# Mamba projections: tangent of u in PSUM, rates in two column tiles, steps in two row tiles, the step's bias as a weight row

**Profiler page.** How to read it: one execution, slowest core, us unless ns; L and a number is a source line. 1 busy time by engine, 2 the same in 40 slices (tenths; PEclk the granted TensorE clock), 3 DMA queues, 4 the chain that set the end, 5 groups by cost and what they waited for, 6 DMA issues and landing times. The chain is left out here.

```text
span 3718.6 us, 71471 instructions
## 1 busy us (share of the span) xinstructions
PE 3242.4 (87%) x20426; PEld 1975.1 (53%) x20426; DVE 2709.5 (73%) x3850; ACT 1902.9 (51%) x3820; POOL 2168.1 (58%) x1311
## 2 busy tenths in 40 slices
PE   8969985888888888888888685999898985999999
PEld 4445543454554454454445474566576864555555
DVE  2459986999999999999999587344454236656565
ACT  2237764666666666666666463444343543334343
POOL 2237776999999999999999553222221112222222
PEclk9979987999999999999999895999898985999999
DMA  2224445666665656666666341100100113333332
GB/s 83 77 98 170 173 169 178 188 191 187 189 190 188 192 190 188 190 188 187 189 190 190 91 108 48 26 25 25 30 26 23 44 50 67 78 71 72 72 71 59
DMA packets 274493, 443.43 MB, mean 119 GB/s; under 512 B 123256, under 2 KB 206568, under 8 KB 266216
## 3 DMA queue, kind: packets, MB, share of 16 engines
q1 hardware_dynamic: 274408, 442.37, 39.7%
HBM read 358.44 MB, written 79.74 MB: 118 GB/s over the span
## 5 line engine op out<-in xcount | busy, mean ns | idle before, releaser
L1137 POOL TENSOR_TENSOR scan.part<-scan.state,scan.bc 128x992 f32<-128x992 f32 x512 | 1156.3, 2299 | 55.3 <-DVE scan.state L1086 27.6
L893 PE MATMUL scan.y_ps<-scan.part,keep.ident 128*128 128x496 f32 x2048 | 987.4, 622 | 65.9 <-POOL scan.part L1137 65.5
L989 ACT ACTIVATE scan.decay_ps<-scan.ins,scan.a_neg 128x494 f32<-128x494 f32 x768 | 513.1, 673 | 450.5 <-DVE scan.state L1086 450.4
L893 PEld LDWEIGHTS scan.y_ps<-scan.part,keep.ident 128*128 128x128 f32 x2048 | 387.3, 203 | 554.1 <-issue 345.3
L1086 DVE TENSOR_TENSOR_SCAN scan.state<-scan.decay_ps,scan.drive 128x496 f32<-128x496 f32 x576 | 645.3, 1164 | 9.0 <-ACT scan.decay_ps L989 9.0
L2572 POOL TENSOR_TENSOR moe2.accT<-moe2.accT,moe2.wy 128x256 f32<-128x256 f32 x217 | 157.1, 724 | 442.0 <-DVE moe2.wy L2539 442.0
L2496 ACT ACTIVATE moe2.hid<-moe2.hid_ps,moe2.b 128x256 f32<-128x256 f32 x496 | 207.8, 470 | 341.9 <-PE moe2.hid_ps L2445 341.9
L2528 DVE TENSOR_SCALAR moe2.hid<-moe2.hid_ps,moe2.b 128x256 f32<-128x256 f32 x496 | 217.2, 479 | 189.6 <-PE moe2.hid_ps L2445 189.5
L1064 DVE TENSOR_TENSOR scan.drive<-scan.dtu_ps,scan.bc 128x992 f32<-128x992 f32 x288 | 334.8, 1163 | 8.1 <-ACT scan.dtu_ps L974 7.9
L938 PEld LDWEIGHTS scan.shared_ps<-scan.diag,scan.dtuT 124*128 124x128 f32 x2048 | 250.6, 193 | 79.0 <-issue 76.9
L2445 PE MATMUL moe2.hid_ps<-moe2.now,moe2.w 64*128 64x256 f32 x1984 | 283.7, 405 | 5.4 <-ACT moe2.now L2509 5.4
(11 more groups left out here) (284 smaller groups left out, 5234.4 us busy)
## 6 DMA issues: line engine op xcount, KB each, us to landing
scan.bc<-rates SPq DMA_DIRECT2D x384, 496.0 KB, 4.4
scan.ins<-spill SPq DMA_DIRECT2D x32, 1488.0 KB, 8.0
spill<-min.kept SPq DMA_DIRECT2D x32, 992.0 KB
scan.bc<-rates SPq DMA_DIRECT2D x128, 248.0 KB, 3.7
moe2.gates<-spread SPq DMA_DIRECT2D x62, 512.0 KB, 6.2
spill<-min.steps SPq DMA_DIRECT2D x32, 496.0 KB
tok.xt<-xT SPq DMA_DIRECT2D x16, 512.0 KB, 4.4
min.x<-turned.normT SPq DMA_DIRECT2D x32, 124.0 KB, 2.4
```

The lines of the kernel that those rows point to most:

```text
L893: last = pe.matmul(y_ps[:, k, 0:PAIR], ident[:, :], part[n % DEPTH][:, k, :], start=False, stop=(n == STATES - 1), skip_group_check=True)
L989: act.activation((kept_decay if n in PE_DRIVES else decay)[k][:, :, 1:L], dt[:, :, 1:L], ACT.Exp, scale=a_neg[:, k, n:n + 1]).then_inc(dec ...
L1137: pool.tensor_tensor(part[n % DEPTH][:, :, :], state[n % DEPTH][:, :, :], over_tiles(bc[n % RING][:, 1, :], KH), ALU.mult).then_inc(parted, 1)
```

**Starting point.**

| what | value |
|---|---|
| median of three runs | 3730.3 us (3727.5 to 3730.33) |
| the profiled execution | 3720.45 us, span 3718.6 us |
| mean granted TensorE clock | 0.914 |
| busy, whole span | PE 87%, DVE 73%, ACT 51%, POOL 58% |
| matmuls of the xs projection, first and last start | 235.3 and 531.8 us |
| additions into steps, first and last start | 268.2 and 560.1 us |

**Computes.**

```python
xz = jnp.einsum('bld,ed->ble', x, in_proj_w)
xs, z = jnp.split(xz, 2, axis=-1)
...
u = _silu(jnp.swapaxes(xc, 1, 2) + conv_b)          # xc: causal convolution of xs, 4 taps
x_dbl = jnp.einsum('ble,fe->blf', u, x_proj_w)
dt_in, Bm, Cm = jnp.split(x_dbl, [DT_RANK, DT_RANK + D_STATE], axis=-1)
dt = jax.nn.softplus(jnp.einsum('blr,er->ble', dt_in, dt_proj_w) + dt_proj_b)
...
y = y * _silu(z)
```

**Patch.** The tangent of u is written to a PSUM bank, tu_ps, with one buffer for both halves, in place of SBUF tiles, and the second tangent waits until the first product has read the bank; ScalarE and VectorE put z's tangent and the gate between the two halves of u. The rates' product becomes two column tiles, one for each sequence, 64 output partitions and 248 columns each; bcs then has the two sequences on top of each other and the rates are stored in four transfers in place of two. The steps' product becomes two row tiles, one for each sequence, in two rounds; its bias is a row of w_dt that meets a row of ones, which the eviction of bcd_ps adds through a per-partition bias. Magnitude and positive part each become one instruction over both halves. w_x, w_dt and the unit row are cleared by VectorE before the weights are loaded.

```diff
--- before.py
+++ after.py
@@ -471,7 +471,7 @@
 U, SZ, DT = range(3)
 
 
-def mamba_in(nc, io, spill, rates, normT):
+def mamba_in(nc, io, spill, rates, normT, ident):
 
 
 
@@ -484,29 +484,32 @@
         taps = sc.sb("taps", [P, CONV, DI])
         w_conv = sc.sb("w_conv", [P, DI, CONV])
         b_conv, half_b = sc.sb("b_conv", [P, KH]), sc.sb("half_b", [P, KH])
-        w_x = sc.sb("w_x", [P, KH, BC + RANK])
+        w_x = sc.sb("w_x", [P, KH, D])
         w_dt = sc.sb("w_dt", [P, DI])
-        b_dt = sc.sb("b_dt", [P, KH])
+        unit_row = sc.sb("unit_row", [P, 1])
         slots, halves = range(SLOTS), range(KH)
         rows = [slice(b * D, (b + 1) * D) for b in range(2)]
         x = [sc.sb(f"x{s}", [P, PAD + L]) for s in slots]
-        conv, tu = ([[sc.sb(f"{n}{s}{k}", [P, 2, L]) for k in halves] for s in slots] for n in ("conv", "tu"))
-        tz = [sc.sb(f"tz{s}", [P, 2, KH, L]) for s in slots]
+        conv = [[sc.sb(f"conv{s}{k}", [P, 2, L]) for k in halves] for s in slots]
+        sz = [sc.sb(f"sz{s}", [P, 2, KH, L]) for s in slots]
         kept = [sc.sb(f"kept{s}", [P, 2, KH, PAIR]) for s in slots]
         steps = [sc.sb(f"steps{s}", [P, KH, PAIR]) for s in slots]
-        bcs = [sc.sb(f"bcs{s}", [BC + RANK, PAIR]) for s in slots]
-        mag, back, lost, pos = (sc.sb(n, [P, KH, PAIR]) for n in ("mag", "back", "lost", "pos"))
+        bcs = [sc.sb(f"bcs{s}", [P, L]) for s in slots]
+        back, lost, pos = (sc.sb(n, [P, KH, PAIR]) for n in ("back", "lost", "pos"))
+        mag = sc.sb("mag", [P, KH, PAIR])
         expo, logs, most = ([sc.sb(f"{n}{s}", [P, KH, PAIR]) for s in slots] for n in ("expo", "logs", "most"))
 
         xs_ps = sc.ctx.enter_context(nc.psum_tensor("min.xs_ps", [P, 2, 512], F32))
         z_ps = sc.ctx.enter_context(nc.psum_tensor("min.z_ps", [P, 2, 512], F32))
-        dt_ps = [sc.bank(f"dt_ps{k}") for k in halves]
-        bcd_ps = sc.bank("bcd_ps")
+        dt_ps = sc.ctx.enter_context(nc.psum_tensor("min.dt_ps", [P, KH, 512], F32))
+        bcd_ps, tu_ps = sc.bank("bcd_ps"), sc.bank("tu_ps")
 
         weights_in, padded, taps_ready = (sc.sem(n) for n in ("weights_in", "padded", "taps_ready"))
         x_in = [sc.sem(f"x_in{s}") for s in slots]
-        seen, xs_done, z_done, tz_ready, conv_ready, tu_ready, u_ready, sz_ready = (
-            sc.sem(n) for n in ("seen", "xs_done", "z_done", "tz_ready", "conv_ready", "tu_ready", "u_ready", "sz_ready"))
+        conv_ready = sc.sem("conv_ready")
+        straight_done = sc.sem("straight_done")
+        seen, xs_done, z_done, sig_ready, tu_ready, u_ready, sz_ready, cleared = (
+            sc.sem(n) for n in ("seen", "xs_done", "z_done", "sig_ready", "tu_ready", "u_ready", "sz_ready", "cleared"))
         bcd_done, bcs_kept = sc.sem("bcd_done"), sc.sem("bcs_kept")
         rates_sent = [sc.sem(f"rates_sent{s}") for s in slots]
         dt_done, mag_ready, expo_ready, back_ready, lost_ready, log_ready, pos_ready, most_ready, dt_ready = (
@@ -546,10 +549,16 @@
                 def store_rates(t, s):
                     n = number(t, s)
                     sp.wait_ge(bcs_kept, n + 1)
-                    for r in range(2):
-                        sp.dma_start(rates[bass.ds(n, 1), :, r:r + 1, :].rearrange("a n x c -> (a n) (x c)"),
-                                     bcs[s][r * STATES:(r + 1) * STATES, :]).then_inc(rates_sent[s], 16)
-
+
+                    sp.sem_inc(seen, 1)
+                    for b in range(2):
+                        for r in range(2):
+                            of = b * D + r * STATES
+                            sp.dma_start(rates[bass.ds(n, 1), :, r:r + 1, b * L:(b + 1) * L]
+                                         .rearrange("a n x c -> (a n) (x c)"),
+                                         bcs[s][of:of + STATES, :]).then_inc(rates_sent[s], 16)
+
+                sp.wait_ge(cleared, 3)
                 for b in range(2):
                     sp.dma_start(w_in[rows[b], :], io["in_w"]).then_inc(weights_in, 16)
                 sp.dma_start(w_conv[:, :, :].rearrange("p d j -> p (d j)"),
@@ -558,19 +567,22 @@
                 for to, of in ((slice(0, BC), slice(RANK, RANK + BC)), (slice(BC, BC + RANK), slice(0, RANK))):
                     sp.dma_start(w_x[:, :, to], io["x_w"][:, of].rearrange("(k p) f -> p k f", p=P)
                                  ).then_inc(weights_in, 16)
-                sp.dma_start(w_dt[BC:BC + RANK, :], io["dt_w"]).then_inc(weights_in, 16)
-                for dst, name in ((b_conv, "conv_b"), (b_dt, "dt_b")):
-                    sp.dma_start(dst[:, :], io[name].rearrange("(k p) -> p k", p=P),
-                                 allow_slow_non_contiguous=True).then_inc(weights_in, 16)
+                for b in range(2):
+                    of = b * D + BC
+                    sp.dma_start(w_dt[of:of + RANK, :], io["dt_w"]).then_inc(weights_in, 16)
+                    sp.dma_start(w_dt[of + RANK:of + RANK + 1, :], io["dt_b"].rearrange("(a d) -> a d", a=1)
+                                 ).then_inc(weights_in, 16)
+                sp.dma_start(b_conv[:, :], io["conv_b"].rearrange("(k p) -> p k", p=P),
+                             allow_slow_non_contiguous=True).then_inc(weights_in, 16)
                 pipeline(sp, PAIRS, SLOTS, [(0, load), (2, store_gate), (3, store_rates), (4, store_steps)])
                 for s in slots:
                     sp.wait_ge(gate_spilled[s], 16 * TURNS)
-                    sp.wait_ge(rates_sent[s], 32 * TURNS)
+                    sp.wait_ge(rates_sent[s], 64 * TURNS)
                     sp.wait_ge(dt_spilled[s], 16 * TURNS)
 
             @block.tensor
             def _(pe):
-                pe.wait_ge(weights_in, 16 * 8)
+                pe.wait_ge(weights_in, 16 * 10)
                 pe.wait_ge(taps_ready, CONV)
                 pe.wait_ge(padded, 2)
 
@@ -602,55 +614,71 @@
                     wait_before(pe, bcs_kept, t, s)
                     for k in halves:
                         pe.wait_ge(u_ready, n * KH + k + 1)
-                        last = pe.matmul(bcd_ps[0:BC + RANK, 0:PAIR], w_x[:, k, :], kept[s][:, U, k, :],
-                                         start=(k == 0), stop=(k == KH - 1))
+                        pe.sem_inc(seen, 1)
+                        for b in range(2):
+                            last = pe.matmul(bcd_ps[rows[b], 0:L], w_x[:, k, :], kept[s][:, U, k, b * L:(b + 1) * L],
+                                             start=(k == 0), stop=(k == KH - 1), skip_group_check=True)
                     last.then_inc(bcd_done, 1)
 
                 def project_steps(t, s):
                     pe.wait_ge(bcs_kept, number(t, s) + 1)
-                    wait_before(pe, mag_ready, t, s, KH)
-                    wait_before(pe, pos_ready, t, s, KH)
-                    for k in halves:
-                        pe.matmul(dt_ps[k][:, 0:PAIR], w_dt[BC:BC + RANK, k * P:(k + 1) * P],
-                                  bcs[s][BC:BC + RANK, :], start=True, stop=True).then_inc(dt_done, 1)
+                    wait_before(pe, mag_ready, t, s)
+                    wait_before(pe, pos_ready, t, s)
+                    pe.sem_inc(seen, 1)
+                    for crossed in range(2):
+                        if crossed:
+
+                            pe.wait_ge(straight_done, (number(t, s) + 1) * 2)
+                            pe.sem_inc(seen, 1)
+                        for b in range(2):
+                            k = (crossed + b) % 2
+                            ranks = slice(b * D + BC, (b + 1) * D)
+                            pe.matmul(dt_ps[:, k, b * L:(b + 1) * L], w_dt[ranks, k * P:(k + 1) * P],
+                                      bcs[s][ranks, :], start=True, stop=True, skip_group_check=True
+                                      ).then_inc(dt_done if crossed else straight_done, 1)
                 pipeline(pe, PAIRS, SLOTS, [(0, project_xs), (1, project_bcd), (0, project_z), (1, project_steps)])
 
             @block.scalar
             def _(act):
+                act.wait_ge(weights_in, 16 * 10)
+                act.wait_ge(cleared, 5)
+
                 def tanh_z(t, s):
 
                     wait_reuse(act, sz_ready, t, s)
                     act.wait_ge(z_done, number(t, s) + 1)
-                    act.activation(tz[s][:, :, :, :], z_ps[:, :, :].rearrange("p b (k c) -> p b k c", k=KH)[:, :, :, 0:L],
-                                   ACT.Tanh, scale=0.5).then_inc(tz_ready, 1)
-
-                def tanh_u(t, s):
-                    wait_reuse(act, u_ready, t, s, per=KH)
-                    for k in halves:
-                        act.wait_ge(conv_ready, number(t, s) * KH + k + 1)
-                        act.activation(tu[s][k][:, :, :].rearrange("p b t -> p (b t)"),
-                                       conv[s][k][:, :, :].rearrange("p b t -> p (b t)"), ACT.Tanh).then_inc(tu_ready, 1)
```

(71 more changed lines are left out.)

**Estimate beforehand.** VectorE was taken to set the pace before, at 9.42 us a pair, and GpSimd's loop after, at 8.2. The 1.22 us gain times 32, about 39 us, gave 3730 - 39 + 1 = 3692 us, range 3670 to 3710.

**Effect.** Change in run time: -1.4%.

The kernel after takes 3676.7 us (3674.7 to 3677.3, four runs); the kernel before took 3728.9 us on the same chip (3724.6 to 3730.3, four runs). The ratio is 0.9862, 95% interval 0.9846 to 0.9878: 52 us or 1.4% faster.

The account below looks back on a forecast made before the run.

Parts of the forecast that it names:

- The size of the gain a pair: Projections: a pair of sequences falls from 9.42 to 8.2 us, a gain of 1.22 us, times 32 about 39 us.
- VectorE's load: Projections: 2.9 us a pair comes off VectorE, busy 93% before, leaving it about 6.4 us.
- the step on TensorE: Rates' and steps' products, 3.8 us a pair before, cost roughly half when side by side in tiles.
- The product: VectorE's product that makes u falls from 2118 ns to 0.66 to 0.70 us with the tangent in PSUM.
- GpSimd's loop binds next: Projections: six GpSimd instructions, positive part, round trip and hand-over make 16.4 us in two pairs, 8.2 us a pair.
- the hand-overs: Part of GpSimd's two-pair loop in the projections, put at about 0.7 us of its 16.4.
- The pair before: Projections before the change: a pair takes (560.1 - 268.2) / 31 = 9.42 us, by the starts in the table.
- off the end path: Projections: TensorE's order stays off the path that sets the end; no time of its own was given.
- The set-up: Ahead of the projections: clearing the weight tiles before their loads and two more loads give back about 1 us.
- The counter-case: Projections: single-bank hand-overs cost 1.6 us a pair, tiles do not overlap: 9.8 us a pair, about 3743 us; slower, chance 0.03.

**Why the prediction was right.**

Forecast were 3692 us, measured 3677, and the mechanism that moved the time was the forecast one. The size of the gain a pair was put too small, VectorE's load came out in part by luck, the step on TensorE was half right, and 9 us between the medians stay open.

**The main cause, shown.** VectorE set the pace of the projections because the product that makes u, with both operands in SBUF, was held up by GpSimd. With the whole change it fell from 2118 to 671 ns and a pair of sequences from 9.63 to 8.27 us, which is 42.3 us over the stage, of the 43.3 us between the two profiles' spans. The 42.3 us come apart in three steps. Everything but the tangent gave 298.6 - 294.0 = 4.6 us (3717.5 us against 3722.8 beside it). One SBUF tile for the tangent, with the gate (z's product, which reads PSUM) between the two halves of u, gave 294.0 - 279.8 = 14.2 us more (3701.0 us, the product at 1525 ns). Moving this one tile to PSUM, and nothing else, gave the last 279.8 - 256.3 = 23.5 us. In the kernel before, the tangent in PSUM with its new order alone gave 36.0 us (3687.3 us). With GpSimd's three instructions cut from 992 to 8 columns in the kernel before, which leaves most of the steps uncomputed, the same product on the same SBUF tiles took 672 ns and the kernel 3674.8 us, in one run. How it is held up can be read in the timeline of the kernel before, GpSimd's rows and then VectorE's:

```profile
410.17 2.28 POOL L727 TENSOR_TENSOR min.lost<-min.expo,min.back 128x992 f32<-128x992 f32 x1 [0.97 <-DVE min.back L717]
412.68 2.46 POOL L731 TENSOR_TENSOR min.most<-min.pos,min.lost 128x992 f32<-128x992 f32 x1 [0.23 <-POOL min.lost L727]
```

```profile
411.42 4.25 DVE L700 SCALAR_TENSOR_TENSOR min.kept<-min.tu,min.conv 128x496 f32<-128x496 f32 x2
415.59 1.24 DVE L690 SCALAR_TENSOR_TENSOR min.kept<-min.tz,min.z_ps 128x496 f32<-128x496 f32 x2
```

```profile
412.91 2.76 DVE L700 SCALAR_TENSOR_TENSOR min.kept<-min.tu,min.conv 128x496 f32<-128x496 f32 x1
```

The two products start at 411.42 in the middle of one GpSimd instruction and end at 415.67, 0.53 us after the next has ended at 415.14; the last row is the second of them by itself. Alone, two of them take 1.34 us. So it is not a slower rate but a wait until GpSimd's instruction is over, once for each product. It is so throughout the trace: 58 of the 64 products took over 0.75 us, and every one of these ended 0.53 us (0.530 to 0.535) after a GpSimd instruction did. With the tangent in PSUM all 64 took 0.67 to 0.68 us. GpSimd loses a little too, 2.46 us for 2.28. The Trainium skill, "SBUF — State Buffer", section "Who interferes with whom", says that a VectorE instruction with two SBUF inputs contends with a GpSimd instruction that reads SBUF, that one with at most one SBUF input outside the two-port modes does not, and that the one that comes second waits until the other is through; the trace agrees, with these ends and with 2118 ns against 671.

**The product: right; VectorE's load: right in part by luck.** I forecast 0.66 to 0.70 us for the product and about 6.4 us a pair for VectorE; measured were 0.671 us and 76.6% of 8.27, 6.3 us. But 93% of my 9.42 us a pair, less the 2.9 us of the product, leaves 5.9 and not 6.4. Most of what filled the difference I had not forecast: VectorE's round trip (1 + e) - 1 rose from 1199 to 1541 ns in the mean, as it now meets GpSimd's additions in every second pair. ScalarE, for which I forecast near 7 us a pair, took 79% of 8.27, 6.5 us.

**GpSimd's loop binds next: right.** I forecast a loop over two pairs: positive part, round trip, six GpSimd instructions, 16.4 us. The trace of the kernel after has it, GpSimd first, then VectorE:

```profile
409.68 2.29 POOL L761 TENSOR_TENSOR min.lost<-min.expo,min.back 128x992 f32<-128x992 f32 x1 [2.06 <-DVE min.back L750]
412.11 2.29 POOL L765 TENSOR_TENSOR min.most<-min.pos,min.lost 128x992 f32<-128x992 f32 x1
414.35 4.56 POOL L777 TENSOR_TENSOR min.steps<-min.most,min.logs 128x992 f32<-128x992 f32 x2
419.52 2.29 POOL L761 TENSOR_TENSOR min.lost<-min.expo,min.back 128x992 f32<-128x992 f32 x1 [0.61 <-DVE min.back L750]
421.94 2.31 POOL L765 TENSOR_TENSOR min.most<-min.pos,min.lost 128x992 f32<-128x992 f32 x1
```

```profile
408.85 0.67 DVE L750 TENSOR_SCALAR min.back<-min.expo 128x992 f32<-128x992 f32 x1
...
416.92 2.52 DVE L750 TENSOR_SCALAR min.back<-min.expo 128x992 f32<-128x992 f32 x1
...
424.38 1.19 DVE L744 TENSOR_SCALAR min.pos<-min.dt_ps 128x992 f32<-128x992 f32 x1 [0.82 <-POOL min.most L765]
425.49 0.67 DVE L750 TENSOR_SCALAR min.back<-min.expo 128x992 f32<-128x992 f32 x1
```

The round trip at 408.85 releases the subtraction at 409.68, and the additions follow to 418.91; the next subtraction starts at 419.52, the next sum ends at 424.25, the positive part that waited 0.82 us for it starts at 424.38 and the next round trip at 425.49. That closes after 425.49 - 408.85 = 16.64 us, 8.32 a pair. The mean of 8.27 is lower, as most turns take about 16.6 us but three only 15.6 to 16.1. Of the 16.64 us the six GpSimd instructions are 13.74, the positive part 1.19 (forecast at most 1.36), the round trip 0.67, and the hand-overs the rest, 1.04 where I had put 0.7. That term was too small mostly because GpSimd idles 0.61 us behind its additions: the round trip of that pair starts at 416.92 beside them and takes 2.52 us in place of 0.67, because it is held up as the product was. With the positive part in two buffers the wait was gone and a pair took 7.90 us, though the kernel's time, 3672.1 us, can't be told from that with one buffer.

**The pair before: too small.** I took the first and last start of the additions into the steps over 31 and got 9.42 us. They come two at a time, so that 31 is too large a divisor; the round trips give 9.63. The gain a pair was therefore 1.36 us and not 1.22, about 4 us over 31 pairs, though the new pair took 8.27 and not 8.2.

**TensorE "off the end path": half right.** I forecast that its order would not set the pace, and its two shortened products half as long. In the kernel after VectorE waits for it 1.5 us in 180. But with the tangent moved alone TensorE was busy 98 to 99% of the time and a pair took 8.47 us in place of 8.27, 262.6 - 256.3 = 6.3 us over the stage. The tiles, with the instructions fused beside them, are worth about that once the product is short, and 4.6 us while it is long. The rates' matmuls went from 39.0 us for 20.5 pairs, 1.90 a pair, to 1.06, about the half that I expected; the steps' from 1.97 to 1.40 only. They run in two rounds, and the second waits for the first (3.8 us of idle time in 22 pairs); that this is why they gained less is not shown. The Trainium skill, "TensorEngine Tiling (Array Packing)", section "Gotcha 1: PSUM Pressure", says that different row tiles cannot access the same PSUM bank at the same time; no run here tried the four products in one round.

**The set-up: right.** Between the last scaling of the convolution in the stage ahead (213.9 and 212.8 us) and the first xs matmul (235.3 and 234.9 us) lie 21.4 us in the kernel before and 22.1 in the one after: 0.7 us for clearing and two more loads, where I had said 1 us. The four stores of the rates cost nothing that a wait shows.

**What the medians add: open.** The profiles differ by 43.3 us, the medians by 52.2. The profiled run of before, 3720.5 us, lies below its timed ones (3724.6 us and more), and on the two chips of the later runs the kernel before had medians of 3727.4 and 3722.8 us. A second profile of it has the same 298.6 us in the projections, and the scan varies by 10 us over eight traces whichever kernel it is, so the missing 9 us are hardly in the changed stage. Which stage had them in the timed runs no trace shows.

The counter-case, hand-overs through the one PSUM bank that make a pair 9.8 us, did not come: in the kernel after the gate's first instruction starts at 414.07 us and the second product at 415.24, right behind the gate's second and without a wait. VectorE's waits for the tangent (25.5 us in 180) come almost all in every second pair, ahead of the first half, where ScalarE has the logarithms and two table loads to do (407.55 to 412.45 us).

**What to carry to other kernels.**

Where an instruction of VectorE takes several times as long in one place as its like does elsewhere, and GpSimd works beside it, count its SBUF inputs first: moving one of two inputs to PSUM took 0.85 us off each here (1525 to 671 ns) and 23.5 us off the stage, putting another instruction between the two halves had brought 14.2 before that, and shorter matmuls alone gave 4.6 of 42 us. What binds next can be forecast by following the single buffers around two periods, which gave 16.4 us for a measured 16.6 over two pairs. For the time of a period take an instruction that comes once in each, and don't add up the busy times of one engine's groups.

**What the runs showed of the hardware.**

- VectorE's one-input instruction from SBUF to SBUF, the round trip of 992 columns, is caught as well: 0.67 us alone, 2.52 us in the kernel after when it starts at 416.92 beside two GpSimd additions (414.35 to 418.91) and ends at 419.44, again 0.53 us behind them. It passes 992 columns in the 0.67 us that the product takes for 496; whether it runs in one of the two-port modes named above no view shows. Reading PSUM, the positive part of the same size took 1.18 to 1.19 us in all 32 pairs of the kernel after, with GpSimd at work.
- TensorE's granted clock was 1.00 in 100 us without idle time (GpSimd cut to 8 columns), 0.98 and 1.00 with 0.6 us idle in 100 and 1.6 in 80 (the tangent moved alone), and 0.91 to 0.95 with 7 to 13 us idle in 100 (before and after), a mixture of its two levels of 2.4 and 1.2 GHz. It does not fall in step with the idle time: 7.2 us idle had 0.91, 12.9 us had 0.94. Busy times read at such a clock, and added up over groups that overlap, made TensorE look slower than it is: with the old products I had added up 8.7 us a pair, and with TensorE never idle a pair took 8.23.
- Two held-up products back to back cost more than two apart. In the kernel before, the first half took 1.38 us in the mean and the second, right behind it, 2.56; with the gate, which reads PSUM, between them and one tile for both they took 1.48 and 1.52.
